# Three pieces of VectorE's work change places within a step of an attention and expert-routing kernel

### What is the reference?

```python
h = gelu(layernorm(x) grouped by 4 @ W + b)              # 128 x 64 tokens of width 128
n = layernorm(h)                                         # attention in 128 sequences of 64, 8 heads
scores = einsum('bld,hd,bsd->bhls', n @ Wq.T, mixing, n @ Wk.T) + (n @ Wb.T)[:, :, None, :]
h = h + (softmax(scores / 4) @ values) @ Wd.T + bd
n = layernorm(h)                                         # mixture of 6 experts
probs = softmax(n @ w_gating)
gate1, idx1 = max(probs), argmax(probs)                  # the best expert of each token
gate1 = gate1 / (gate1 + second best + 1e-9)
h = h + gate1 * expert[idx1](n)                          # gelu(layernorm(n) * gamma @ w1) @ w2
```

### What does the change do?

The sweep goes from the second quarter to the first, the row statistics from the second to the third, and the mixing product of head 3 from the third to the fourth. The scratch of the sweep goes from `bank[1]` to `bank[0]`, and where the pipeline drains TensorE waits for the whole sweep ahead of the position matmuls.

```diff
--- before.py
+++ after.py
@@ -772,6 +772,7 @@
                             need(pe, b_cn, n - 1)
                         else:
                             need(pe, b_cn, T * NG)
+                            need(pe, c_z, ARGMAX * (g5 + 1))
                             need(pe, c_rt, ROUTE * (g5 - 1) + 4)
                         need(pe, c_z, ARGMAX * g5 + 5)
 
@@ -961,10 +962,11 @@
             bc = lambda a, n=E: a.unsqueeze(2).to_broadcast([P, T, n])
             c0 = PV_END + (T + 1) * E
             at = [bank[0][:, c0 + i * T * E:c0 + (i + 1) * T * E].rearrange("p (t e) -> p t e", t=T) for i in range(2)]
-            c1 = PV_END + T * (E + 1)
-            zc = bank[1][:, PV_END:c1].rearrange("p (t e) -> p t e", t=T)
-            zm = bank[1][:, c1:c1 + T * E].rearrange("p (t e) -> p t e", t=T)
-            r4 = [bank[1][:, c1 + T * E + i * T:c1 + T * E + (i + 1) * T] for i in range(4)]
+            c1 = c0 + 2 * T * E
+            c2 = c1 + T * (E + 1)
+            zc = bank[0][:, c1:c2].rearrange("p (t e) -> p t e", t=T)
+            zm = bank[0][:, c2:c2 + T * E].rearrange("p (t e) -> p t e", t=T)
+            r4 = [bank[i // 2][:, c2 + T * E + i % 2 * T:c2 + T * E + (i % 2 + 1) * T] for i in range(4)]
 
             def argmax(g, kr, n):
 
@@ -1058,12 +1060,14 @@
                         sc = bank[4 + t % 2][:, :].rearrange("p (h s) -> p h s", h=H)
                         v_.tensor_reduce(mx[:, t % 2, :], sc, X, ALU.max).then_inc(b_mx, 1)
                         if t == 3 and runs(S1):
+                            mix(3, last=False)
                             mix(4, last=True)
                         dve.wait_ge(b_mx, n + 1)
                         need(dve, b_exp, n - 1)
                         v_.tensor_tensor(pr[:, t % 2, :, :], sc, mx[:, t % 2, :].unsqueeze(2).to_broadcast([P, H, SEQ]),
                                          ALU.subtract).then_inc(b_sub, 1)
                     elif t == 3 and runs(S1):
+                        mix(3, last=False)
                         mix(4, last=True)
                     if t == 0 and runs(0):
                         token_stats(u, par % 2)
@@ -1093,7 +1097,7 @@
                                 ins = v_.tensor_copy(v_to(k1, 1, q, odd), v_from(src, q, odd))
                         ins.then_inc(b_vv, 1)
                     if t == 2 and runs(S1):
-                        for h in (1, 2, 3):
+                        for h in (1, 2):
                             mix(h, last=False)
 
 
@@ -1103,22 +1107,21 @@
                     n = g * T + tt
                     if runs(s):
                         need(dve, b_pv, n + 1)
-                    if t == 1:
-                        chosen(1)
+                    if t == 0:
+                        chosen(1, 2)
                     if t == 2:
                         routed(1)
                     if t == 3:
                         routed(5)
                     if runs(s):
                         v_.reciprocal(rden[:, tt % 2, :, :], cp[:, :, :, DH]).then_inc(b_rd, 1)
-                    if t == 1:
-                        chosen(2)
+                    if t == 0:
+                        chosen(3, 4, 5, 6, 7, 8)
+                    if t == 2:
+                        routed(2, 3)
                         row_stats(0)
-                        chosen(3)
+                        routed(4)
                         row_stats(2)
-                        chosen(4, 5, 6, 7, 8)
-                    if t == 2:
-                        routed(2, 3, 4)
                     if t == 3:
                         routed(6, 7, 8)
                     if runs(s):
```

### What did one profiled run look like?

How to read it: one execution, slowest core, us unless ns; L and a number is a source line. 1 busy time by engine, 2 the same in 40 slices (tenths; PEclk the granted TensorE clock), 3 DMA queues, 4 the chain that set the end, 5 groups by cost and what they waited for, 6 DMA issues and landing times.

```text
span 582.4 us, 15720 instructions
## 1 busy us (share of the span) xinstructions
PE 491.1 (84%) x4183; PEld 374.8 (64%) x4184; DVE 401.3 (69%) x1397; ACT 345.0 (59%) x773; POOL 359.2 (62%) x606
## 2 busy tenths in 40 slices
PE   2789999968999999899878899986139999999992
PEld 1689999843555545555535555545039999999992
DVE  6778889526777889888878888797724555554550
ACT  1779999967766677676666666653014444444440
POOL 5667888733335677777767777777723454544553
PEclk9999999988999999999999999998559999999997
DMA  9446667300000000000000000001121222222220
GB/s 329 146 133 178 170 178 238 110 1 2 1 2 2 6 16 20 21 20 12 18 13 19 19 14 14 20 16 35 51 66 47 62 67 67 67 62 69 67 58 16
DMA packets 30323, 35.66 MB, mean 61 GB/s; under 512 B 5040, under 2 KB 18994, under 8 KB 30274
## 3 DMA queue, kind: packets, MB, share of 16 engines
q1 hardware_dynamic: 25344, 26.28, 15.8%
q0 software_dynamic: 4256, 8.53, 4.5%
q10 hardware_dynamic: 674, 0.27, 0.2%
HBM read 25.73 MB, written 9.66 MB: 61 GB/s over the span
## 4 chain that ended last, share of the span: by engine, by line
PE 51%; DVE 15%; POOL 12%; issue 11%; ACT 6%; DMA 3%; DVEq 1%; SPq 0%; POOLq 0%; ACTq 0%
PE bank L854 10%; PE bank L861 9%; PE bank L736 5%; PE bank L664 5%; POOL rs L368 4%; POOL rows L388 3%; DVE xs L1030 3%; PE bank L807 3%; PE bank L677 3%; PE bank L794 3%; PE bank L753 2%; PE bank L764 2%; DVE mx L1059 2%; PE bank L808 2%; PE bank L718 2%
## 5 line engine op out<-in xcount | busy, mean ns | idle before, releaser
L483 POOL DMA_INDIRECT out<-eo,er x69 | 68.0, 985 | 79.6 <-DVE eo L1179 76.6
L388 POOL DMA_INDIRECT rows<-row,pos x64 | 67.2, 1051 | 24.1 <-issue 23.2
L1172 DVE TENSOR_SCALAR xs<-w_sb,cols 128x512 f32 x69 | 34.2, 495 | 61.0 <-PE bank L854 59.6
L854 PE MATMUL bank<-ext,xs 128*128 128x128 f32 x552 | 75.7, 281 | 0.0
L861 PE MATMUL bank<-w_sb,xs 128*128 x552 | 73.9, 278 | 0.0
L736 PE MATMUL bank<-xs,qt 128*64 128x512 f32 x256 | 69.9, 624 | 3.7 <-DVE xs L1030 3.3
L1059 DVE TENSOR_REDUCE mx<-bank 128x8 f32<-128x512 f32 x64 | 43.9, 686 | 38.1 <-PE bank L739 35.2
L854 PEld LDWEIGHTS bank<-ext,xs 128*128 128x128 f32 x552 | 68.9, 196 | 1.3 <-issue 1.3
L664 PE MATMUL bank<-w_sc,xt 128*128 128x128 f32 x512 | 69.6, 279 | 0.0
L861 PEld LDWEIGHTS bank<-w_sb,xs 128*128 128x128 f32 x552 | 68.0, 194 | 0.1
L633 ACT ACTIVATE xs<-bank 128x512 f32<-128x512 f32 x69 | 41.2, 597 | 45.2 <-PE bank L854 44.2
(11 more groups left out here) (163 smaller groups left out, 1011.1 us busy)
## 6 DMA issues: line engine op xcount, KB each, us to landing
xs<-in_x SPq DMA_DIRECT2D x64, 256.0 KB, 2.8
er<-rows SPq DMA_DIRECT2D x69, 66.0 KB, 1.8
w_sb<-in_w SPq DMA_DIRECT2D x12, 256.0 KB, 4.9
out<-eo,er POOLq DMA_INDIRECT x69
rows<-row,pos POOLq DMA_INDIRECT x64, 2.4
rows<-pad SPq DMA_DIRECT2D x12, 66.0 KB, 3.1
cst<-in_cf SPq DMA_DIRECT2D x1, 493.0 KB, 4.9
w_att_sb<-in_w_att SPq DMA_DIRECT2D x1, 330.0 KB, 7.2
```

Source lines behind the costliest of these rows:

```text
L388: nc.gpsimd.indirect_dma_start(out=rows[:, :], out_offset=bass.IndirectOffsetOnAxis(ap=pos[:, k, t:t + 1], axis=0), in_=row[:, k, t, 0:ROW ...
L483: nc.gpsimd.indirect_dma_start(out=out, out_offset=bass.IndirectOffsetOnAxis(ap=token, axis=0), in_=eo[:, on.k(0, 4), :], in_offset=None, ...
L854: ins = mm(bank[2 + on.k(2)][:, c * P:(c + 1) * P], w1c[:, on.k(2), c * P:(c + 1) * P], ext[:, on.k(2), :], start=True, stop=True, skip_gr ...
```

### How long did it take before?

| | |
|---|---|
| time, median of 3 | 584.95 us |
| the profiled execution | 584.49 us, span 582.4 us |
| TensorE (PE) | 491.1 us, 84% of the span |
| VectorE (DVE) | 401.3 us, 69% |
| ScalarE (ACT) | 345.0 us, 59% |
| GpSimd (POOL) | 359.2 us, 62% |
| chain that ended last | PE 51%, DVE 15%, POOL 12%, issue 11%, ACT 6% |

### What happened to the run time?

New time over old: 1.0134, so slower.

The kernel became slower: 592.26 us (median of 4 runs, 591.37 to 594.1) against 584.66 us (median of 4, 584.01 to 585.4) for the kernel before on the same chip. The ratio is 1.0134, with a 95% interval of 1.0105 to 1.0163, so about 7.6 us.

A forecast was written before the change was run, and what follows sets the result against it. TensorE almost always busy, VectorE's and GpSimd's chains closing steps together; over some ten steps, 0 to 0.2 us gain against 0 to 0.4 us loss each, 2 us faster to 4 us slower, likeliest 584.5 us; range 577.5 to 589.5 us.

The forecast's parts named there:

- Its mechanism: Attention's steady steps: most time freed on VectorE reappears as the next scores' wait on mixing products; a held second product adds up to 0.4 us.
- VectorE's own chain: Attention steps: sweep and statistics delay the third tile's softmax; moving them removes 0.96 us, scores up to about 1 us sooner.
- the size of the hold: Last quarter of a step: a second mixing product, 0.42 us, where held, lengthens the step by up to 0.4 us.
- a gain of 0 to 0.2 us: Some ten full steps where the VectorE chain still decides a little: each 0 to 0.2 us shorter.
- reappear as a wait of the next scores on mixing products: Start of the next step's scores: most of the freed time returns as this wait, since GpSimd's chain is not shortened.
- The way to the other side: GpSimd's chain has more slack than shown: 0.96 us in ten steps returns, about 575.5 us; faster by over 0.2%: 0.41.

### Why was the prediction wrong?

The prediction said about 584.5 us, no change, with 589.5 us as the upper end; it was 592.26 us. Its mechanism was right, and its sum failed twice: a term was taken too small, and another was missing. The missing one most likely carried the time out of the range: with the clock's falls behind the scores' wait taken away, by matmuls of constants in that wait, the changed kernel took 588.84 us.

**The main cause of the loss** is the mixing product of head 3, which the change puts beside GpSimd's mask product (`cbm`). There VectorE's products do not go on until the mask product is done. Two of them, which take 0.93 us elsewhere, take 3.01 us and end 0.70 us after the mask product, where a single one ended 0.29 us after it; the next scores wait for both. Moved alone in the kernel before, this product made it 0.89% slower (0.60 to 1.18%); taken back out of the whole change, it left 0.58% of the 1.34%; and with heads 3 and 4 both ahead of the mask product, the kernel was 0.46% faster than before the change (0.21 to 0.70%).

**Right: in the late steps the freed time on VectorE does not shorten a step.** The prediction saw that a chain over TensorE's value products, ScalarE's copies, GpSimd's mask product and the last mixing product closes a step at the same moment as VectorE's own chain. With the sweep and the statistics moved but the product of head 3 left in place, and four matmuls of constants on TensorE in its wait for the mixing products, the kernel took 585.32 us against 584.89 us. The wait for the third tile's softmax fell, but the last mixing product, begun earlier, was held for 2.42 us and still ended 0.3 us after the mask product. Only in the first three full steps, in which the scores do not wait for mixing products, did the earlier softmax shorten a step, by 0.26 to 0.38 us; the late ones became up to 0.18 us longer.

**Failed step 1: the size of the hold in the sum.** "A loss of 0 to 0.4 us" a step was set against "a gain of 0 to 0.2 us", and the middle came out near zero. In the late steps the scores start 0.82 to 0.84 us after the mask product instead of 0.35 to 0.44 us, and the late steps of full clock are 0.23 to 0.36 us longer: the loss is near its upper end, and the gain does not show. The whole change with the matmuls of constants in TensorE's wait is 0.72% slower (0.48 to 0.95%), 4.2 us, of which 3.5 us go when the product is put back. The row of the held product, 0.88 us instead of about 0.4 us, was enough to say that a second product begun beside the mask product has to end one product later; the prediction left open whether it would be held.

**Failed step 2: a missing term.** The prediction said that the freed time would "reappear as a wait of the next scores on mixing products", and counted that as zero. It does reappear there, 13.5 us in all instead of 3.3 us in the attention stage, but in one piece: waits of 0.96 us for the softmax and 0.16 us for the mixing products became 0.18 and 1.30 us. Behind three of seven such waits of 1.3 us in the profile the granted clock of TensorE fell to half, and each of those steps was about 1.5 us longer than a step of the same kernel without a fall. Four matmuls of constants in that wait, in each of the last eight full steps, took the ratio to the kernel before from 1.0134 to 1.0072 where the change is whole, and from 1.0058 to 1.0012 where the product is back; in neither pair do the intervals overlap. So the clock's share is about 0.5 to 0.6 points, some 3 to 3.6 us of the 7.6 us.

**The way to the other side** that the prediction named, that GpSimd's chain has slack to give, did not come: in the late steps the scores start a fixed 0.82 to 0.84 us after the mask product, and once no mixing product is beside it they wait 0.7 to 0.9 us for the mask product itself.

### What carries over to other kernels?

Where two chains end a step at nearly the same moment, the relief of one can be worth nothing, as in the late steps here; what counts of a move is what it adds to the other. Before moving an elementwise operation of VectorE, look at what GpSimd does in its new stretch: an instruction that takes twice its usual time there was the sign here, and a second one queued behind it. Idle time that is only gathered is not free on TensorE: a wait of 1.3 us in place of several short ones can cost the clock as well, and the granted clock by step shows it where the waits do not.

### What did the runs show of the hardware?

VectorE's tensor_scalar from one SBUF tile to another (0.4 us each in a row, 1.72 us for four) stood still while GpSimd's 1.90 us product of two SBUF tiles ran, and ended about 0.3 us after it. VectorE's maximum over a PSUM bank kept its usual 0.68 us beside such a product (the one at 296.53 us in the kernel before, where the mask product runs from 295.82 to 297.72). The Trainium skill, page "SBUF — State Buffer", section "Who interferes with whom", says that VectorE in a mode with two ports and GpSimd exclude one another for a whole instruction. The trace agrees with the exclusion: 3.01 us for two products (records of 2.61 and 0.48 us). That these products run in such a mode no run here shows. The page also says that whoever issues first keeps the ports. The records don't show that order: the first product was held although its record begins 0.41 us before the mask product's (299.75 and 300.16). Why is open.

TensorE's clock fell to 0.50 in the step from 283.67 us, after a wait of 1.29 us, and stayed at 1.00 for the 5 us after 302.90 us, behind a wait of 1.30 us. The two levels, 1.2 and 2.4 GHz, are those of the Trainium skill, page "TensorE: Matmul & The Clock Gate", section "What's actually happening". What decides between the two steps isn't shown by these runs. That the falls behind this wait go when TensorE is kept busy in it is shown: three kernels with matmuls of constants in the wait have none there in their profiles.
